# A scattered table on TensorE: one float32 product for each tile in place of one bfloat16 product with two pieces

**Profile.** One profiled execution on the slowest core, in us unless ns is written; L12 is line 12 of the kernel. 1 busy time (PEld: TensorE's weight loads), 2 busy tenths in 40 slices (PEclk: granted clock), 3 DMA queues, 4 the chain that ended last, 5 costly groups with the idle time before them and its releaser, 6 DMA issues. The chain is left out here.

```text
span 6676.6 us, 80314 instructions
## 1 busy us (share of the span) xinstructions
PE 4561.3 (68%) x21659; PEld 2796.4 (42%) x21659; DVE 4942.5 (74%) x11084; ACT 3028.1 (45%) x6119; POOL 3254.6 (49%) x3345
## 2 busy tenths in 40 slices
PE   3554567866597887955998996686776877768000
PEld 1123356755443433422776664344444444434000
DVE  8997767779867667687556997877877878777443
ACT  2333334434443434445333553376766867667000
POOL 3334766754372552711554444607246072460777
PEclk7555689988898999977999998999999999999555
DMA  4544388879753544545445776676676766658444
GB/s 158 172 153 147 110 248 272 263 252 290 247 155 99 151 115 135 156 120 175 151 152 174 246 248 196 191 248 206 209 228 188 253 207 211 223 185 240 153 153 145
DMA packets 1092815, 1272.49 MB, mean 191 GB/s; under 512 B 138248, under 2 KB 696325, under 8 KB 1092052
## 3 DMA queue, kind: packets, MB, share of 16 engines
q1 hardware_dynamic: 825262, 841.06, 38.8%
q0 software_dynamic: 119168, 259.73, 14.9%
q10 hardware_dynamic: 147946, 166.58, 7.0%
HBM read 751.05 MB, written 525.91 MB: 191 GB/s over the span
## 5 line engine op out<-in xcount | busy, mean ns | idle before, releaser
L828 POOL DMA_INDIRECT pool<-HA,src x1568 | 1516.7, 967 | 1685.1 <-POOLq L55 1085.3
L88 PE MATMUL ps<-ident,pool 128*128 128x128 f32 (+1 forms) x5684 | 893.7, 286 | 622.3 <-DVE pool L1786 238.3
L88 PEld LDWEIGHTS ps<-ident,pool 128*128 128x128 f32 (+1 forms) x5684 | 684.6, 146 | 1160.8 <-issue 862.7
L835 DVE TENSOR_TENSOR_SCAN ps<-keep,ps 128x512 f32<-128x512 bf16 x392 | 506.3, 1292 | 531.1 <-ACT ps L1736 271.1
L464 ACT ACTIVATE pool<-pool,wide 128x128 f32<-128x128 f32 x1568 | 627.1, 480 | 243.2 <-DVE wide L456 228.9
L828 POOL DMA_INDIRECT pool<-HB,src x392 | 406.2, 1036 | 471.0 <-PE ps L1473 176.9
L828 POOL DMA_INDIRECT pool<-HC,src_c x392 | 379.4, 968 | 418.6 <-POOLq L55 299.8
L1908 PE MATMUL ps<-pool,w_sb 128*128 128x512 f32 x980 | 518.8, 613 | 64.0 <-DMA w_sb<-in_L_gnn_W_dram 47.4
L1953 POOL DMA_INDIRECT pool<-XZ,perm x392 | 384.9, 982 | 295.3 <-PEq L1941 176.2
L1524 DVE TENSOR_TENSOR pool<-pool,ps 128x512 f32<-128x512 f32 x392 | 266.6, 681 | 257.0 <-PE ps L1436 256.4
L1444 PE MATMUL ps<-pool 128*128 128x512 f32 x784 | 403.3, 597 | 31.4 <-DVE pool L835 31.4
(11 more groups left out here) (316 smaller groups left out, 10622.6 us busy)
## 6 DMA issues: line engine op xcount, KB each, us to landing
pool<-HA SPq DMA_DIRECT2D x728, 256.0 KB, 2.6
HA<-pool SPq DMA_DIRECT2D x388, 256.0 KB, 2.6
HA<-pool ACTq DMA_DIRECT2D x340, 256.0 KB, 2.8
Z<-pool SPq DMA_DIRECT2D x240, 256.0 KB
pool<-Z SPq DMA_DIRECT2D x240, 256.0 KB
XH<-pool SPq DMA_DIRECT2D x97, 512.0 KB, 3.8
pool<-XH SPq DMA_DIRECT2D x194, 256.0 KB, 4.9
HB<-pool ACTq DMA_DIRECT2D x194, 256.0 KB, 3.1
```

The costliest lines, as they stand in the source:

```text
L88: t = nc.tensor.transpose(out[:, j * p:(j + 1) * p], tile[:p, j * P:(j + 1) * P], ident[:p, :p])
L828: pool.indirect_dma_start(out=out[:, j, :], out_offset=None, in_=table, in_offset=bass.IndirectOffsetOnAxis(ap=cols[:, w * J + j:w * J + j ...
L835: return nc.vector.tensor_tensor_scan(out, m.keep[:, w * WIN:(w + 1) * WIN], x, 0.0 if before is None else before[:, WIN - 1:WIN], ALU.mul ...
```

**Starting point.**

| what | value |
|---|---|
| profiled execution, its own time | 6678.3 us |
| its span | 6676.6 us |
| loop of the free places, first to last start of its first operation | 212.3 to 386.6 us |
| stretch 212 to 290 us | VectorE busy 76.68 of 78.00 us, TensorE 43.85, granted clock 0.50 |
| stretch 290 to 388 us | VectorE busy 95.86 of 98.00 us, TensorE 55.66, granted clock 0.50 |
| one layer norm step in the loop (VectorE's starts) | 381.69 to 384.65 us |
| gathers of the stage (GpSimd) | 62.9 to 525.0 us |
| scatters of the stage (GpSimd) | 591.9 to 842.3 us |

**Computes.**

```python
edge_index = jnp.stack([src, dst])
h = jnp.maximum(_layernorm(x, axis=-1), 0.0)
x = x + _L0_gnn_ref(h, edge_index, ...)     # 3 passes h[src] -> segment_sum by dst
h = jnp.maximum(_layernorm(x, axis=-1), 0.0)
x = x + _L1_gnn_ref(h, edge_attr_128, src, dst, ...)   # 3 hops of attention
...
x = x + _L2_gnn_ref(...)                    # 2 relation passes
...
x = x + _L3_gnn_ref(...)                    # 5 layers with batch norm
```

**Modification.** The loop builds the table of whole numbers itself: its right factor is 196 columns of float32 with `c_val` unsplit, its left factor is float32 too, and six new buffers hold them (seven before). The split into a multiple of 256 and a rest is made once, behind the loop, on the 128x196 result. The six linked operations of the split ahead of the loop go.

```diff
@@ -501,6 +501,8 @@
+    RF = 6
+    free = [tile(m, 64, 4)[:, k * 324:(k + 1) * 324] for k in range(RF)]
@@ -618,7 +620,7 @@
             for c in range(TILES):
                 pe.wait_ge(s["fo"], c + 1)
-                nc.tensor.matmul(m.ps[1][:, 0:2 * TILES], lo1[c % RH], hi1[c % RH], start=(c == 0), stop=(c == TILES - 1)).then_inc(s["fm"], 1)
+                nc.tensor.matmul(m.ps[1][:, 0:TILES], free[c % RF][:, 0:P], free[c % RF][:, P:P + TILES], start=(c == 0), stop=(c == TILES - 1)).then_inc(s["fm"], 1)
@@ -697,12 +699,11 @@
             def vacant(w):
                 for c in range(w * J, (w + 1) * J):
-                    if c < RH:
+                    if c < RF:
                         v.wait_ge(s["hm"], TILES)
-                    after(v, s["fm"], c - RH + 1)
-                    nc.vector.tensor_scalar(lo1[c % RH], m.iota2[:, 0:P], elo[:, c:c + 1], None, ALU.is_equal)
-                    nc.vector.tensor_scalar(hi1[c % RH][:, 0:TILES], m.iotac[:, 0:TILES], c_ke[:, c:c + 1], vhi[:, c:c + 1], ALU.is_equal, ALU.mult)
-                    nc.vector.tensor_scalar(hi1[c % RH][:, TILES:2 * TILES], m.iotac[:, 0:TILES], c_ke[:, c:c + 1], c_val[:, c:c + 1],
+                    after(v, s["fm"], c - RF + 1)
+                    nc.vector.tensor_scalar(free[c % RF][:, 0:P], m.iota2[:, 0:P], elo[:, c:c + 1], None, ALU.is_equal)
+                    nc.vector.tensor_scalar(free[c % RF][:, P:P + TILES], m.iotac[:, 0:TILES], c_ke[:, c:c + 1], c_val[:, c:c + 1],
                                             ALU.is_equal, ALU.mult).then_inc(s["fo"], 1)
@@ -736,9 +737,6 @@
-            split(v, nc, link, c_val, 256, vhi, res1, tmp, 0)
-            link(nc.vector.tensor_scalar(vhi, vhi, 256.0, None, ALU.mult))
-            link(nc.vector.tensor_copy(c_val, res1))
@@ -762,7 +760,9 @@
             v.wait_ge(s["fm"], TILES)
-            nc.vector.tensor_copy(run_, m.ps[1][:, 0:2 * TILES]).then_inc(s["tq"], 1)
+            link(nc.vector.tensor_copy(res1, m.ps[1][:, 0:TILES]))
+            split(v, nc, link, res1, 256, vhi, run_[:, TILES:2 * TILES], tmp, 0)
+            nc.vector.tensor_scalar(run_[:, 0:TILES], vhi, 256.0, None, ALU.mult).then_inc(s["tq"], 1)
```

**Estimate beforehand.** VectorE was taken to bound the loop of the free places: a period from 10.7 to 8.7 us, overlap included, the loop from some 175 to 142 us. The gain of some 33 us gave 6650 us, range 6632 to 6688.

**Outcome.** The edit hardly moved the run time (-0.47%).

The kernel after took 6651.7 us (median of six runs, 6648.26 to 6652.58) beside 6682.34 us for the kernel before (six runs, 6680.34 to 6684.51): a ratio of 0.9953, with a 95% interval of 0.9940 to 0.9966. That is 30.6 us less. Its profiled execution has a span of 6649.6 us, where before had 6676.6.

What follows compares the result with a forecast made beforehand.

Steps and rivals of the forecast that it cites:

- What bounds the loop: Loop of the free places: VectorE binds, busy 76.68 of 78.00 us, while TensorE idles 79.8 us.
- The time of a tile: VectorE in the loop: a tile falls from 0.64 to 0.44 us, a period from 10.7 to 8.3 us.
- the right factor to stay at 0.24 us: VectorE's remaining right-factor operation, now writing float32 from bfloat16, was to keep two elements a cycle and 0.24 us.
- the left factor grow by 0.03 to 0.04 us: VectorE's left factor, 0.16 us a tile before, was to grow by some 0.03 to 0.04 us.
- the speed of mixed types: VectorE: two elements a cycle expected, from a copy of 2048 elements in 1219 ns, 0.6 ns each.
- TensorE and the overlap: Loop: float32 products 0.65 us apart at clock 0.50, twelve 7.8 us, nearly level with VectorE; a period 8.7 us with overlap.
- imperfect overlap: Loop: about 0.4 us added to the 8.3 us period, though six buffers let TensorE work through a layer norm step.
- The moved split: Split goes from ahead of the loop to behind it, about as many linked operations: near zero.
- What carries the gain to the end: After the loop: VectorE's order carries later loops, GpSimd's scatters wait for them; some 33 us should reach the end whole.
- The other sides: Two cases against the forecast: exposed weight loads (near 6704 us) and slower VectorE (gain 6 to 8 us); no separate chances.
- each product's weight loads stand exposed behind its wait: TensorE in the loop: a product about 1.0 us, TensorE binds at 196 us, kernel near 6704 us; no own chance given.
- VectorE at one element a cycle: Middle case when VectorE writes float32: 0.61 us a tile, gain only 6 to 8 us; no own chance given.

**Why the prediction was right, and which term was off.**

The main cause of the 30.6 us is that VectorE makes two operations a tile in place of three, in a loop that it alone paces. It was busy 58.98 of 60 us in the middle of the loop before and after, a tile fell from 0.64 to 0.49 us, and the loop of 196 tiles fell from 174.3 to 144.2 us. In a kernel whose product was already cut to 196 columns, with VectorE's types all bfloat16 as before, leaving out one of the three operations took 46.2 us off the loop and 47.5 us off the kernel.

**What bounds the loop.** The prediction said VectorE, from its busy share and from TensorE's idle time. Right, and shown: with TensorE's bfloat16 product cut from 392 to 196 columns and VectorE unchanged the ratio to the kernel before was 1.0004 (0.9995 to 1.0014).

**The time of a tile.** The prediction forecast 0.44 us, a period of twelve tiles and a layer norm step of 8.3 us. The tile measured 0.49 us and the period 12 x 0.49 + 2.96 = 8.84 us. This is the step that was mis-sized. The prediction took the right factor to stay at 0.24 us when it is written in float32, as if an operation from bfloat16 to bfloat16 already ran at the speed of one that writes float32. Yet it let the left factor grow by 0.03 to 0.04 us for the same change of type, and the two don't go together. It took the speed of mixed types, 0.6 ns a column, from a copy of 2048 columns that goes the other way, from float32 to bfloat16, and that size held; it did not ask how fast the operation was that it replaced. The trace before could tell: in the counting loop 128 columns of bfloat16 took 0.16 us and 392 took 0.23, or 0.27 ns a column. With one half of the right factor written as two operations of 98 columns each took 0.215 us beside 0.24 for 196, or 0.26 ns a column. The left and the right factor grew by 0.04 and 0.05 us when they became float32, 324 columns in all: 0.09 us, or 0.28 ns more a column, which about doubles the 0.26. This puts the whole growth down to the columns; the fixed part was not measured apart with float32 output. The Trainium skill, "VectorE: DVE Perf Modes", section "What auto-detection actually checks", states this rule: an operation with one source takes four elements a cycle if every tensor is 16-bit with a step of one and source and destination lie in SBUF with even or equal sizes, and two if only the second holds. The trace agrees: 0.26 ns a column became about 0.54 with a float32 output.

Over the whole loop the type costs 0.084 us a tile: with bfloat16 factors and one half left out a tile took 0.40 us and the loop 127.8 us, against 0.49 and 144.2 in the kernel after. Of the 46 us that the left-out operation was worth, float32 took back 16.

**TensorE and the overlap.** The prediction put TensorE at 7.8 us a period, nearly level with VectorE, and added 0.4 us for imperfect overlap. The 0.65 us a product held for a granted clock of 0.50, the clock of the loop before. With float32 products the granted clock in the loop was 0.80 to 0.85. That is a mean of stretches at 1.2 GHz (0.50 from 249 to 255 us) and at 2.4 GHz (1.00 from 259 to 265 us), and TensorE still idled 45.9 us in the loop, waiting for VectorE. With every product made twice the clock was 1.00 from 222 us on, a product took 0.33 us, and the loop 146.0 us, 1.8 more. The 0.4 us was not spent: VectorE never waited for TensorE in the loop. This error and the mis-sized tile (0.05 x 12 = 0.6 us a period) nearly cancel, and that is luck: 8.7 forecast, 8.84 measured; 142 us for the loop forecast, 144.2 measured, and 6650 us forecast beside 6651.7.

**The moved split.** The prediction took it for near zero, as the same operations only change their place. It is a loss of 1.3 us: ahead of the loop 1.9 us of VectorE's work became a wait for TensorE's prefix products, which grew from 0.66 to 2.66 us, so nothing was won there; behind the loop 1.3 us came on. The loop also began 0.7 us later, but some 0.5 of that stood already ahead of the place where the split had been (the operation that follows the copy of the counts started at 199.86 us, where it was 199.40), and the start varied from 212.3 to 214.4 us among the kernels measured.

**What carries the gain to the end.** The prediction said that VectorE's order and GpSimd's scatters behind it pass the gain on whole. Right: the loop gave 30.1 us, the first scatter came 29.3 us earlier, the next stage's first gather 29.1 and the last stage's 30.4. The two profiled executions end 27.0 us apart, the medians 30.6.

**The other sides.** The case that each product's weight loads stand exposed behind its wait, 1.0 us a product and 6704 us, did not come: the loop kept a tile of 0.49 us, TensorE idled 45.9 us in it, and products that followed each other at the full clock took 0.33 us, loads and all. VectorE at one element a cycle, 0.61 us a tile, did not come either: a tile took 0.49 us.

**What to carry to other kernels.**

Cost a short VectorE operation as a fixed part and a part for its columns: here 0.19 us of 0.24 us were fixed, so one operation fewer a tile was worth more (46 us of the loop) than the speed of those that stay (16 us). Before a type is widened, ask at what rate the operation runs now, not only at what rate the new one will: bfloat16 to bfloat16 ran at 0.26 ns a column, bfloat16 to float32 at about twice that. Look also at what follows an operation that moves: here six operations of 1.9 us ahead of a wait for TensorE were free, as without them the wait was 2.0 us longer, while the five that now stand behind the loop cost 1.3 us.

**What the runs showed that had not been expected.**

TensorE's granted clock in the loop differed with the products: 0.50 with bfloat16 products (392 or 196 columns, 0.64 or 0.40 us a tile), 0.80 to 0.85 with float32 products of 196 columns, and 1.00 from 222 us on with two of them a tile. The dearer product thus came with the faster clock, and twice the products cost the loop 1.8 us. A price for TensorE read at a clock of 0.50 was an upper bound here.
